# A routed expert layer on one core: three weight places, two shared chunks ahead, gathers that wait for each other

## The chip, the cores and the metric

One core of a Trainium2 chip runs the whole program. The metric is the device time of one execution in microseconds, lower is better. The program is one launch with no work on the host.

## What is computed

Four layers follow one another on x of shape [4, 1024, 256] (4096 tokens of 256 features, float32): an attention by damped waves, a feed-forward net with quantised weights, an attention in windows of 128, and a net of experts. Each is added to its input and normalised over the features. The change touches the last layer alone:

```python
scores = softmax(xt @ Wr)                     # 8 experts
topk_w, topk_idx = top_k(scores, 2)
topk_w = topk_w / (topk_w.sum(-1) + 1e-20)
out_all = einsum('etd,edh->eth', silu(xt @ Wg[e]) * (xt @ Wu[e]), Wd[e])
out = sum over the two chosen experts of out_all * topk_w
shared = (silu(x @ Sg) * (x @ Su)) @ Sd
x = layernorm(x + out + shared)
```

Wg and Wu are 256 x 512 for each expert, Wd is 512 x 256; Sg, Su and Sd have the same shapes.

## The kernel before

**Products.** A float32 operand is split into a high part that TensorE takes in one pass and the low part that is left. A product is three passes (`three`, L1604 to L1606): high by high, low by high, high by low. ScalarE mostly makes the high part by a copy, VectorE the low part by a subtraction.

**The last layer's stages.** The tokens lie in X, 128 to a row block, in 8 chunks of 512.

1. Routing. TensorE turns every chunk's rows (L1881), ScalarE copies them out of PSUM into `rx`, two buffers in turn (L592), TensorE makes the router's scores (L1889). VectorE then works through one chain over all tokens (L1402 to L1489): softmax, the best two, a place for each choice in a list sorted by expert and filled up to tiles of 128 rows, 71 tiles in all (NE). Two products on TensorE (L1915, L1916) count the places. ScalarE scales 32 pieces of a table (L642), TensorE multiplies it out (`token_table`, L1924), and VectorE writes `token_of` (L1493), the token that stands in each row of each tile. Chunk 0 of the shared expert is woven in.
2. Tiles. GpSimd fetches the tokens of a tile with an indirect DMA (`fetch`, L879) into an SBUF stage and writes four tiles at a time to a list in DRAM (`keep`, L886), which ScalarE's DMA queue brings back tile by tile (`rows`, L685). For each tile TensorE turns the rows (L1962), makes gate and up, turns the product (L1978) and makes down; ScalarE has the silu (L676), VectorE the product `hb` (L1549), and SP stores the result in DRAM (`expert_outputs`). The weights of an expert take 1.5 MB. They lie in two places by the expert's number (even, odd); GpSimd splits the next expert's weights (`split_expert`, two operations at L874 and L876) and issues its loads (`load_expert`, L900). GpSimd's order is written out by hand: which batch of fetches stands ahead of which split.
3. Last stage. When all 71 results are stored, GpSimd gathers the two results of each token: 8 indirect DMAs for each chunk, 64 in a row with no wait between them (`gather`, L922). Meanwhile TensorE is to work on shared chunks 1 to 7: turning the rows (`x_transpose`, L1909), gate and up in four parts j, then down. ScalarE has silu (L658) and the high part Hh (L664); VectorE has hb (L1521), the low part Hl (L1525), the sum with what was gathered (`gated`, L1505, which waits for the eight gathers of its chunk), the statistics (L1511, L1514) and the sum with the shared result (`added`, L1539). After its gathers GpSimd makes the scale of the layernorm (`deviation4`, L931 to L936, with a power at L934), for chunks 0 to 2, 3 and 4, 5, 6 and 7. ScalarE normalises (L650), in between its work for shared chunks 6 and 7 and behind it, and SP stores.

An engine works its instructions in order: one that waits holds up all behind it.

Of the kernel before, what the change touches and what calls it, by code (L numbers as in the profile page):

```python
# [12 lines left out]
P = 128  # L13
# [34 lines left out]
STAGES = 6  # L48

# [29 lines left out]
def build(nc, cst, xT, x, wqkvgT, wave_cols, bias_cols, coupling_rows, woutT, bout, wgu_rows, wd_rows, wqk_T, wo_rows, bo, wr, experts, out):  # L79
    ctx = ExitStack()  # L80
    with ctx:
# [11 lines left out]
        def sem(name):  # L93
# [16 lines left out]
        XD = nc.dram_tensor("tokens", [T, D], F32).ap()  # L110
        YS = nc.dram_tensor("expert_outputs", [NE * P, D], F32).ap()
# [74 lines left out]
        rx = sb("rx", [P, 2, KD, CH])  # L186
# [19 lines left out]
        place["at"] = kept + EARLY_AT  # L206
        SWh, SWl = sb("SWh", [P, EW], F32R), sb("SWl", [P, EW], F32R)
        raw_at = place["at"]
        raw = sb("raw", [P, 2, EW])
# [3 lines left out]
        columns = sb("columns", [P, P], F16)  # L213
        gate = sb("gate", [P, 2, NT])
# [7 lines left out]
        gs, hb = sb("gs", [P, 2, EH]), sb("hb", [P, 2, EH])  # L222
        heh, hel = sb("heh", [P, 2, 4, P], F32R), sb("hel", [P, 2, 4, P], F32R)
# [9 lines left out]
        EWs = sb("EWs", [P, 2 * SLOT], F32R)  # L233

        place["at"] = slot_at
# [6 lines left out]
        bigt = sb("bigt", [P, NE + 1, E])  # L242
        past = sb("past", [P, NE + 1])
        assert place["at"] <= slot_at + 4 * SLOT
# [3 lines left out]
        tile_of, row_of = sb("tile_of", [P, 2, NT], F16), sb("row_of", [P, 2, NT], F16)  # L248
        assert place["at"] <= slot_at + 8 * SLOT

        place["at"] = slot_at
        gathered = [sb(f"gathered{c}", [P, 2, 4, D]) for c in range(6)]
        place["at"] = raw_at
        gathered += [sb(f"gathered{c}", [P, 2, 4, D]) for c in range(6, NCH)]
        mv4 = sb("mv4", [P, NCH, 4, 2])
        rstd4, nmr4 = sb("rstd4", [P, NCH, 4]), sb("nmr4", [P, NCH, 4])
        d_cnt, d_rt, d_rx = sem("d_cnt"), sem("d_rt"), sem("d_rx")
        (d_ld, d_xt, d_xhi, d_xlo, d_lg, d_max, d_exp, d_oh, d_pre, d_route, d_raw, d_shi, d_slo, d_gu, d_si,
         d_hb, d_hhi, d_hlo, d_dn, d_add, d_xe0, d_xe1, e_t, e_xhi, e_xlo, e_gu, e_si, e_hb, e_ht, e_hhi, e_hlo, e_dn, e_y,
         e_st0, e_st1, w_ready, d_mv, d_rs, d_ln) = (sem("d_" + n) for n in (  # L260
            "ld", "xt", "xhi", "xlo", "lg", "max", "exp", "oh", "pre", "route", "raw", "shi", "slo", "gu", "si",
# [9 lines left out]
        d_raws = [sem("d_raw_" + n) for n in ("0", "even", "odd")]  # L271
# [26 lines left out]
        def _(sp):  # L298
# [24 lines left out]
            sp.dma_start(raw[:, 1], experts[E]).then_inc(d_raw, 16)  # L323
            sp.dma_start(wrr[:], wr).then_inc(d_ld, 16)
            sp.dma_start(raw[:, 0], experts[0]).then_inc(d_raws[0], 16)

            with sp.Fori(0, NCH) as c:
# [4 lines left out]
            sp.wait_ge(d_slo, 1)  # L332
            sp.dma_start(raw[:, 1], experts[1]).then_inc(d_raw, 16)
# [17 lines left out]
        def _(act):  # L351
# [236 lines left out]
            def rows_copied(c):  # L588
                act.wait_ge(d_rt, c + 1)
                wait(act, d_lg, c - 1)  # L590
                bank = c % 2 * 4
                act.activation(rx[:, c % 2], PS[:, bank:bank + 2], ACT.Copy).then_inc(d_rx, 1)  # L592
# [29 lines left out]
            act.wait_ge(d_raw, 16)  # L622
            act.activation(SWh[:], raw[:, 1], ACT.Copy).then_inc(d_shi, 1)
            for c in range(NCH - 2, NCH + 1):
                step_chunk(c, c % 2)
            for c in range(5, NCH):
                rows_copied(c)

            def x_high(n, h, bank):
                act.wait_ge(d_xt, n + 1)
                act.activation(DTh[:, h], PS[:, bank:bank + 2], ACT.Copy).then_inc(d_xhi, 1)
# [3 lines left out]
            x_high(0, 0, 0)  # L637
# [5 lines left out]
            act.wait_ge(d_route, 1)  # L643
            act.wait_ge(d_raws[0], 16)
            act.activation(EWs[:, 0:EW], raw[:, 0], ACT.Copy).then_inc(d_shi, 1)
# [8 lines left out]
            def shared(c, h, after=True, chunks=()):  # L654
                for j in range(4):
                    act.wait_ge(d_gu, 4 * c + j + 1)
                    wait(act, d_hb, 4 * c + j - 1)
                    act.activation(gs[:, j % 2], PS[:, 2 + 2 * (j % 2)], ACT.Silu).then_inc(d_si, 1)  # L658
                    if chunks:
                        normalise(chunks[j // 2], 2 * (j % 2), 2 * (j % 2) + 2)  # L660
                    act.wait_ge(d_hb, 4 * c + j + 1)
                    if j == 0:
                        wait(act, d_dn, 2 * c)
                    act.activation(Hh[:, j], hb[:, j % 2], ACT.Copy).then_inc(d_hhi, 1)  # L664
                if after:
                    x_high(c + 1, 1 - h, 0)
# [29 lines left out]
            shared(0, 0)  # L696
# [11 lines left out]
            act.wait_ge(d_rows, 16 * len(GROUPS))  # L708
            for i in range(4 * (NE // 4) - 3, NE):
                tile(i, i % 2, final=i == NE - 1)  # L710
            h_high_e(NE - 1, 0)
            for c in range(1, NCH - 2):
                shared(c, c % 2)
# [7 lines left out]
        def _(pool):  # L721
# [141 lines left out]
            def split_expert(e):  # L863
                if e == 1:
                    pool.wait_ge(d_raw, 32)
                else:
                    pool.wait_ge(d_raws[e % 2 + 1], 16 * (e // 2))
                if e >= 2:

                    used = pool.value_load(cum_tiles[0:1, e - 2:e - 1], min_val=1, max_val=NE)  # L870
                    pool.wait_ge(e_dn, used)
                hi, lo = (EWs[:, bass.ds(e % 2 * SLOT + i * EW, EW)].rearrange("p (n d) -> p n d", d=D) for i in range(2))
                src = raw[:, e % 2].rearrange("p (n d) -> p n d", d=D)
                pool.tensor_tensor(hi, src, zrow[:, :].unsqueeze(1).to_broadcast([P, EW // D, D]), ALU.add)  # L874
                pool.drain()
                pool.tensor_tensor(lo, src, hi.bitcast(F32), ALU.subtract).then_inc(w_ready, 1)  # L876
# [21 lines left out]
            def load_expert(e):  # L898
                pool.wait_ge(w_ready, e - 1)
                pool.dma_start(raw[:, e % 2], experts[e]).then_inc(d_raws[e % 2 + 1], 16)  # L900
# [11 lines left out]
            for e in range(2, E):  # L912
                split_expert(e)
                if e + 2 < E:
                    load_expert(e + 2)
                if e < 4:
                    gather_tokens(8 * (e - 1), min(8 * e, len(GROUPS)))
# [8 lines left out]
            def deviation4(first, end):  # L926
# [5 lines left out]
                pool.tensor_tensor(nmr4[:, chunks], zeros, mv4[:, chunks, :, 0], ALU.subtract)  # L932
                pool.drain()
                pool.tensor_tensor(rstd4[:, chunks], rstd4[:, chunks], half, ALU.pow)  # L934
                pool.drain()
# [7 lines left out]
            for chunks in ((0, 3), (3, 5), (5, 6), (6, 7), (7, 8)):  # L943
                deviation4(*chunks)

        @block.vector
        def _(dve):
# [434 lines left out]
            def x_low(n, h, bank):  # L1382
                dve.wait_ge(d_xhi, n + 1)
                dve.tensor_tensor(DTl[:, h], PS[:, bank:bank + 2], DTh[:, h].bitcast(F32), ALU.subtract).then_inc(d_xlo, 1)
# [10 lines left out]
            dve.tensor_copy(ones[:], C[:, C_ONE:C_ONE + P])  # L1395
            dve.wait_ge(d_shi, 1)
            dve.tensor_tensor(SWl[:], raw[:, 1], SWh[:].bitcast(F32), ALU.subtract).then_inc(d_slo, 1)
# [16 lines left out]
            for j, (oh, top) in enumerate(((oh1, rt[2]), (oh2, rt[3]))):  # L1414
# [10 lines left out]
                if j == 0:  # L1425

                    dve.scalar_tensor_tensor(sco[:], oh[:], -2.0, sco[:], ALU.mult, ALU.add)
                    dve.drain()
            dve.tensor_tensor(ohr[:].rearrange("p (t e) -> p t e", e=E), oh1[:], oh2[:], ALU.add).then_inc(d_oh, 1)
            dve.tensor_tensor(rt[5][:], rt[2][:], rt[3][:], ALU.add)  # L1430
# [8 lines left out]
            x_low(0, 0, 0)  # L1439
            dve.wait_ge(d_pre, 2)  # L1440
            dve.tensor_copy(tot[:], PS[:, 5, 0:NT * E].rearrange("p (t e) -> p t e", e=E))
# [4 lines left out]
            dve.tensor_tensor(slot[:], inc_[:], tot[:], ALU.subtract)  # L1446

# [5 lines left out]
            dve.tensor_tensor(slot[:], slot[:], PS[:, 4, 0:NT * E].rearrange("p (t e) -> p t e", e=E), ALU.add).then_inc(d_cnt, 1)  # L1453
# [11 lines left out]
            dve.tensor_scalar(of_tile[:], past[:], float(E - 1), None, ALU.min)  # L1465
# [7 lines left out]
            dve.tensor_copy(pos[:], posf[:]).then_inc(d_route, 1)  # L1473
# [6 lines left out]
            dve.scalar_tensor_tensor(row_of[:], tile_of[:], -float(P), posf[:], ALU.mult, ALU.add)  # L1480
            for j in range(2):
                last_ = dve.tensor_tensor(in_tile[:, j], columns[:, 0:NE].unsqueeze(1).to_broadcast([P, NT, NE]),
                                          tile_of[:, j].unsqueeze(2).to_broadcast([P, NT, NE]), ALU.is_equal)
            last_.then_inc(d_tile, 1)
            dve.drain()
# [618 lines left out]
```

## Time and profile before

| | |
|---|---|
| median of 3 runs | 1285.78 us (1284.51 to 1286.31) |
| the profiled execution's own time | 1286.44 us |
| span in its trace | 1284.6 us |
| mean granted clock of TensorE | 0.908 |
| PE busy over the span | 83% |
| routing chain, first to last of VectorE's operations | 609.5 to 644.8 us |
| tiles | 664.9 to 1078.8 us |
| last stage | 1078.8 to 1284.6 us |

The span runs from the first to the last instruction; the execution's own time has 1.84 us more around it. PE's clock has two levels, 2.4 GHz (1.00 in the rows) and 1.2 GHz (0.50). All times below count from the start of the span.

### The profile page before, as it was taken

What the parts mean: (1) busy time and instruction counts of PE and PEld (TensorE: products, weight loads), DVE (VectorE), ACT (ScalarE), POOL (GpSimd) and SP (SyncE); (2) the same over time, 40 slices, a digit from 0 to 9 for tenths busy, and PEclk for the clock granted to TensorE, in tenths of its full rate; (3) what the DMA queues carried; (4) which work ended last, traced back from release to release, by engine and by line L of the source; (5) the groups of instructions that cost most, each with busy time, mean ns of one, the idle gap of its engine ahead of it and who ended that gap; (6) DMA issues with size and microseconds to landing.
All of it is one profiled execution on the core that took longest, in us unless ns stands there. A gap on an engine that the chain in (4) does not pass through costs nothing.

```text
span 1284.6 us, 19492 instructions
## 1 busy us (share of the span) xinstructions
PE 1064.9 (83%) x6040; PEld 926.3 (72%) x6041; DVE 799.5 (62%) x1345; ACT 471.6 (37%) x820; POOL 453.8 (35%) x385
## 2 busy tenths in 40 slices
PE   5699944699999999999376884999999999316996
PEld 4477723699999989999365773788888887215886
DVE  7978898799999976885942331344444443004787
ACT  6636433244444445675331221222323232001345
POOL 3202012234455553221068277744044002771011
PEclk9999975799999999999678897999999999656998
DMA  6100100000000002112036346431311111330002
GB/s 257 50 17 1 74 0 29 1 1 1 0 0 0 1 1 103 51 34 100 0 115 197 116 149 194 148 133 53 102 53 51 55 50 54 106 104 23 1 17 115
DMA packets 40053, 82.05 MB, mean 64 GB/s; under 512 B 5826, under 2 KB 28100, under 8 KB 38596
## 3 DMA queue, kind: packets, MB, share of 16 engines
q0 software_dynamic: 9840, 36.19, 9.0%
q1 hardware_dynamic: 19652, 35.53, 7.6%
q10 hardware_dynamic: 10512, 9.70, 2.5%
q8 instruction: 29, 0.48, 0.2%
q14 instruction: 20, 0.16, 0.0%
HBM read 54.65 MB, written 26.74 MB: 63 GB/s over the span
## 4 chain that ended last, share of the span: by engine, by line
PE 50%; issue 17%; DVE 13%; DVEq 8%; POOL 5%; ACT 3%; another core or an unknown queue 2%; POOLq 1%; DMA 1%; ACTq 0%
PE PS L1604 13%; PE PS L1606 12%; PE PS L1605 12%; POOL gathered L922 5%; PE PS L1978 3%; PE PS L1728 2%; DVEq L1135 2%; DVEq L1240 2%; PE PS L1633 1%; DVE hx L1147 1%; PE PS L1962 1%; PE PS L1889 1%; PE PS L1646 1%; DVEq L1252 1%
## 5 line engine op out<-in xcount | busy, mean ns | idle before, releaser
L1549 DVE TENSOR_TENSOR hb<-PS,gs 128x512 f32<-128x512 f32 x71 | 49.1, 692 | 176.9 <-ACT gs L676 145.8
L1604 PE MATMUL PS<-EWs,xeh 128*128 x284 | 122.9, 433 | 1.2 <-DVE xel L1543 1.2
L1606 PE MATMUL PS<-EWs,xel 128*128 x284 | 114.7, 404 | 0.0
L1605 PE MATMUL PS<-EWs,xeh 128*128 x284 | 114.5, 403 | 0.0
L676 ACT ACTIVATE gs<-PS 128x512 f32<-128x512 f32 x71 | 42.5, 598 | 183.2 <-PE PS L1606 147.8
L1604 PE MATMUL PS<-WGh,bxh 128*128 128x352 f32 x256 | 88.4, 345 | 19.9 <-DVE hv L1234 13.6
L922 POOL DMA_INDIRECT gathered<-expert_outputs,pos x64 | 61.0, 953 | 116.0 <-DMA expert_outputs<-ye 96.8
L1604 PE MATMUL PS<-EWs,heh 128*128 x284 | 87.1, 307 | 16.6 <-issue 14.3
L1728 PE MATMUL PS<-WD,htf 128*128 128x256 f32 x384 | 88.5, 380 | 1.6 <-ACT htf L483 1.5
L681 ACT ACTIVATE heh<-PS 128x512 fp32r<-128x512 f32 x71 | 42.5, 598 | 122.2 <-PE PS L1978 86.0
L1605 PE MATMUL PS<-WGl,bxh 128*128 128x352 f32 x256 | 85.5, 334 | 0.0
L874 POOL TENSOR_TENSOR EWs<-raw,zrow 128x3072 fp32r<-128x3072 f32 x7 | 47.6, 6804 | 107.0 <-PE PS L1606 106.9
L1606 PE MATMUL PS<-WGh,bxl 128*128 128x352 f32 x256 | 85.3, 333 | 0.0
L1553 DVE TENSOR_TENSOR hel<-PS,heh 128x512 fp32r<-128x512 f32 x71 | 49.1, 692 | 53.6 <-ACT heh L681 45.2
L1606 PE MATMUL PS<-EWs,hel 128*128 x284 | 80.8, 285 | 0.0
L1605 PE MATMUL PS<-EWs,heh 128*128 x284 | 80.7, 284 | 0.0
L1728 PEld LDWEIGHTS PS<-WD,htf 128*128 128x128 f32 x384 | 71.2, 190 | 10.9 <-ACT htf L483 2.5
L1604 PE MATMUL PS<-DTh,SWh 128*128 128x512 f32 x128 | 55.4, 433 | 20.7 <-issue 14.3
L1604 PE MATMUL PS<-xh,WQh 128*128 128x512 f32 x128 | 53.7, 420 | 20.0 <-DVE WQl L970 13.2
L1978 PE MATMUL PS<-C,hb 128*128 128x128 f32 x284 | 47.6, 293 | 25.0 <-issue 21.1
L1604 PEld LDWEIGHTS PS<-EWs,xeh 128*128 128x128 f32 x284 | 56.0, 197 | 16.0 <-issue 1.4
L1604 PEld LDWEIGHTS PS<-WGh,bxh 128*128 128x128 f32 x256 | 50.4, 197 | 23.7 <-issue 14.8
(345 smaller groups left out, 3109.1 us busy)
## 6 DMA issues: line engine op xcount, KB each, us to landing
raw<-experts POOLq DMA_DIRECT2D x6, 1536.0 KB
expert_outputs<-ye SPq DMA_DIRECT2D x71, 128.0 KB
xe<-tokens_by_expert ACTq DMA_DIRECT2D x69, 128.0 KB
raw<-experts SPq DMA_DIRECT2D x3, 1536.0 KB, 7.3
xraw<-xT SPq DMA_DIRECT2D x8, 512.0 KB, 5.4
X<-x SPq DMA_DIRECT2D x1, 4096.0 KB, 16.9
tokens<-X SPq DMA_DIRECT2D x8, 512.0 KB, 3.0
y<-X SPq DMA_DIRECT2D x8, 512.0 KB, 2.6
```

The costliest lines, as they stand in the source:

```text
L676: act.activation(gs[:, h], PS[:, 2], ACT.Silu).then_inc(e_si, 1)
L681: act.activation(heh[:, h].rearrange("p a c -> p (a c)"), PS[:, 4 + h], ACT.Copy).then_inc(e_hhi, 1)
L874: pool.tensor_tensor(hi, src, zrow[:, :].unsqueeze(1).to_broadcast([P, EW // D, D]), ALU.add)
L922: pool.indirect_dma_start(out=gathered[c][:, j, t], out_offset=None, in_=YS, in_offset=bass.IndirectOffsetOnAxis(ap=pos[:, j, 4 * c + t:4 ...
L1135: dve.drain()
L1549: dve.tensor_tensor(hb[:, h], PS[:, 3], gs[:, h], ALU.mult).then_inc(e_hb, 1)
L1553: dve.tensor_tensor(hel[:, h].rearrange("p a c -> p (a c)"), PS[:, 4 + h], heh[:, h].rearrange("p a c -> p (a c)").bitcast(F32), ALU.subtr ...
L1604: pe.matmul(out_, wh, vh, start=first, stop=False)
L1605: pe.matmul(out_, wh, vl, start=False, stop=False)
L1606: return pe.matmul(out_, wl, vh, start=False, stop=last_)
L1728: mm = pe.matmul(PS[:, 7, i * D:(i + 1) * D], htf[:, i, k], WD[:, k], start=k == 0, stop=k == FT - 1)
L1978: t = pe.transpose(PS[:, 4 + h, j * P:(j + 1) * P], hb[:, h, j * P:(j + 1) * P], ident)
```

## The change

- **Early chunks.** Shared chunks 0 and 1 (`AHEAD`) are done during routing, 2 to 7 in the last stage. For the two, the product of gate and up stays in float32 (`hidden` on VectorE), and down is one plain float32 pass (`down_wide`) with weights that SP loads a second time, unsplit (`wide_down`, 0.5 MB).
- **Rows kept.** `rx` has six buffers. SP writes the turned rows of chunks 2 to 7 to DRAM (`transposed_kept`, L344), and ScalarE's queue loads each into `late_rows` for its chunk in the last stage (L657); TensorE's `x_transpose` is gone.
- **Weights.** Three places (`SLOTS`). A raw load lands in the low half of its place and is split where it lies. From expert 3 on, the load waits until the expert that had the place is done with its tiles (`load_expert`). The split of expert 0's low part moves ahead of the routing chain on VectorE, its high part to ScalarE's side of it (L664). `of_tile` holds place and expert together, and TensorE reads it three times for two tiles in place of four.
- **GpSimd's order.** The split of expert 1 stands ahead of the second batch of fetches, which has 8 fetches in place of 24; batches of 20, 16, 16 and 3 follow (32 and 7 before).
- **Last stage.** GpSimd waits until the eight gathers of a chunk have landed ahead of the next chunk's. The scale for chunks 0 and 1 is made between the gathers of chunks 6 and 7. ScalarE normalises chunk 0 within shared chunk 6.

```diff
@@ SP
+            def transposed_kept(c):
+                sp.wait_ge(d_rx, c + 1)
+                sp.dma_start(XTD[c], rx[:, c % RX]).then_inc(xt_kept, 16)
...
@@ ACT
+            for n in range(AHEAD):
+                x_high(n, n, rx[:, n])
             for c in range(5, NCH):
                 rows_copied(c)
...
+            act.wait_ge(d_raw, 32)
+            act.activation(hi_of[2], raw_of[2][:], ACT.Copy).then_inc(d_shi, 1)
...
+            act.wait_ge(xt_kept, 16 * (NCH - AHEAD))
+            for n in range(4 * AHEAD):
+                act.wait_ge(d_gu, n + 1)
+                wait(act, d_hb, n - 1)
+                act.activation(gs[:, n % 2], PS[:, 2 + 2 * (n % 2)], ACT.Silu).then_inc(d_si, 1)
             act.wait_ge(d_tile, 1)
...
-            shared(NCH - 2, 0, chunks=(0, 1))
-            shared(NCH - 1, 1, False, chunks=(2, 3))
-            for c in range(4, NCH - 1):
+            shared(NCH - 2, chunks=((), (), ((0, 0, 2),), ((0, 2, 4),)))
+            shared(NCH - 1, chunks=(((1, 0, 2),), ((1, 2, 4),), ((2, 0, 2),), ((2, 2, 4),)))
+            for c in range(3, NCH - 1):
                 normalise(c, 0, 4)
...
@@ POOL
             gather_tokens(0, 2)
             load_expert(2)
+            pool.wait_ge(d_raw, 48)
             split_expert(1)
-            load_expert(3)
-            pool.wait_ge(d_dn, 2)
-            gather_tokens(2, 8)
+            pool.wait_ge(d_dn, 2 * AHEAD)
+            gather_tokens(2, 4)
+            loaded(2)
+            gather_tokens(4, 9)
+            load_expert(3)
+            gather_tokens(9, 13)
+            loaded(3)
+            gather_tokens(13, 17)
+            load_expert(4)
+            loaded(4)
+            gather_tokens(17, len(GROUPS))
...
             for c in range(NCH):
                 gather(c)
-            for chunks in ((0, 3), (3, 5), (5, 6), (6, 7), (7, 8)):
-                deviation4(*chunks)
+                pool.wait_ge(d_gr[c], 16 * 8)
+                if c == NCH - 2:
+                    deviation4(0, 0, 2)
+            for n, (first, end) in enumerate(((2, 5), (5, 6), (6, 7), (7, 8))):
+                deviation4(n + 1, first, end)
...
@@ DVE
+            dve.wait_ge(d_shi, 2)
+            dve.tensor_tensor(lo_of[2], raw_of[2][:], hi_of[2].bitcast(F32), ALU.subtract).then_inc(w_ready, 1)
+            dve.wait_ge(xt_kept, 16 * (NCH - AHEAD))
...
@@ PE
+            for j in range(3):
+                gate_up(0, j)
+            places()
+            gate_up(0, 3)
...
+            down_wide(0)
+            gate_up(1, 2)
+            gate_up(1, 3)
+            token_table(0, NT // 2)
+            down_wide(1)
+            token_table(NT // 2, NT)
             x_transpose_e(0, 0)
```

How the order moves. On GpSimd, the end of the last stage's gathers (each row is a chunk's eight or a part of them; `mv` is what VectorE's statistics left, `d_gathered4` counts the landed gathers of chunk 4), before:

```order
L922 DMA gathered_203<-expert_outputs,pos 128x256 x8
L922 DMA gathered_204<-expert_outputs,pos 128x256 x8
L931 TENSOR_TENSOR rstd_206<-mv_205,C 128x12 [waits d_mv]
L932 TENSOR_TENSOR nmr_207<-zrow,mv_205 128x12
L934 TENSOR_TENSOR rstd_206<-rstd_206,C 128x12
```

and now:

```order
L965 DMA gathered_212<-expert_outputs,pos 128x256 [waits d_gathered5]
L965 DMA gathered_212<-expert_outputs,pos 128x256 x7
L974 TENSOR_TENSOR rstd_215<-mv_214,C 128x8 [waits d_mv,d_gathered6]
L975 TENSOR_TENSOR nmr_216<-zrow,mv_214 128x8
L977 TENSOR_TENSOR rstd_215<-rstd_215,C 128x8 [waits d_p_dev]
L979 TENSOR_TENSOR nmr_216<-nmr_216,rstd_215 128x8 [waits d_p_dev]
L965 DMA gathered_213<-expert_outputs,pos 128x256 x8
```

Each chunk's eight now stand behind a wait for the eight before them, and one scale has moved ahead of the last eight. On ScalarE, shared chunk 6 and the start of 7 (`Hh` is the high part that TensorE's down waits for), before:

```order
L658 ACTIVATE gs<-PS 128x512 [waits d_hb,d_gu]
L664 ACTIVATE Hh<-hb 128x512 [waits d_hb]
L633 ACTIVATE DTh<-PS 128x1024 [waits d_xt]
L658 ACTIVATE gs<-PS 128x512 [waits d_hb,d_gu]
L664 ACTIVATE Hh<-hb 128x512 [waits d_dn,d_hb]
```

and now, from part j = 1 of chunk 6:

```order
L697 ACTIVATE Hh<-hb 128x512 [waits d_hb]
L657 DMA late_rows<-tokens_transposed 128x1024 [waits d_xlo]
L691 ACTIVATE gs<-PS 128x512 [waits d_hb,d_gu]
L682 ACTIVATE X<-X,nmr_216,rstd_215 128x256 [waits d_rs]
L682 ACTIVATE X<-X,nmr_216,rstd_215 128x256
L697 ACTIVATE Hh<-hb 128x512 [waits d_hb]
```

A normalisation, which waits for GpSimd's scale (`d_rs`), now stands ahead of the third Hh of chunk 6, and the row before it loads chunk 7's rows. On VectorE, ahead of the routing chain, before:

```order
L1397 TENSOR_TENSOR SWl<-raw,SWh 128x3072 [waits d_shi]
L1402 TENSOR_REDUCE rt_179<-PS 128x32 [waits d_lg]
```

and now:

```order
L1430 TENSOR_TENSOR DTl<-rx,DTh 128x1024 [waits d_xhi] x2
L1448 TENSOR_TENSOR SWl<-shared_raw,SWh 128x3072 [waits d_shi]
L1450 TENSOR_TENSOR EWs<-raw_of_173,EWs 128x3072 [waits d_shi]
L1462 TENSOR_REDUCE rt_187<-PS 128x32 [waits d_xt_kept,d_lg]
L1464 TENSOR_TENSOR lg<-PS,rt_187 128x256
```

Two low parts and expert 0's split have moved ahead of the chain, and its first operation waits for SP's stores (`d_xt_kept`) too.

## Rows read from the trace of the kernel before

**Rows 1.** Windows: stretch, length, busy (count) of PE, PEld, DVE, ACT, POOL; clock, DMA, GB/s.

```profile
804.00:1078.80 274.80, 269.78 (x1625) 234.47 (x1623) 114.89 (x216) 79.16 (x161) 78.99 (x23) 1.00 0.24 76
...
1094.80:1171.30 76.50, 18.62 (x42) 10.73 (x41) 1.26 (x2) 1.02 (x1) 50.40 (x54) 0.54 0.32 94
...
1179.00:1275.20 96.20, 95.38 (x580) 85.02 (x578) 78.51 (x173) 42.23 (x73) 6.82 (x12) 1.00 0.07 26
```

**Rows 2.** Timeline of PE, last stage: start, length, operation, idle before it, releaser.

```profile
1122.93 0.58 PE L1605 MATMUL PS<-DTl,SWh 128*128 128x512 f32 x1 [2.22 <-issue]
```

**Rows 3.** Timeline of GpSimd, last stage: the first and the last of the 64 gathers.

```profile
1081.19 1.02 POOL L922 DMA_INDIRECT gathered<-expert_outputs,pos  x1 [96.80 <-DMA expert_outputs<-ye]
...
1160.40 0.95 POOL L922 DMA_INDIRECT gathered<-expert_outputs,pos  x1 [0.30 <-issue]
```

**Rows 4.** Timeline of ScalarE during indirect DMAs: first batch, second batch, last stage.

```profile
656.17 0.60 ACT L658 ACTIVATE gs<-PS 128x512 f32<-128x512 f32 x1 [0.90 <-PE PS L1606]
...
690.96 0.60 ACT L676 ACTIVATE gs<-PS 128x512 f32<-128x512 f32 x1 [7.21 <-issue]
...
1171.47 0.60 ACT L658 ACTIVATE gs<-PS 128x512 f32<-128x512 f32 x1 [75.00 <-remote]
```

**Rows 5.** Windows: VectorE's hb of the tiles alone (L1549), from start to start.

```profile
676.69:732.51 55.82, 4.84 (x7) 0.82 0.55 174
757.62:811.14 53.52, 3.46 (x5) 0.78 0.63 207
...
859.88:1059.14 199.26, 27.66 (x40) 1.00 0.20 65
```

**Rows 6.** Timeline of VectorE and ScalarE: routing, and the hb of tile 5 (last row).

```profile
605.91 1.02 ACT L592 ACTIVATE rx<-PS 128x1024 f32<-128x1024 f32 x1 [1.64 <-PE PS L1881]
...
609.48 0.42 DVE L1402 TENSOR_REDUCE rt<-PS 128x32 f32<-128x256 f32 x1 [12.67 <-PE PS L1889]
...
643.75 2.75 ACT L645 ACTIVATE EWs<-raw 128x3072 fp32r<-128x3072 f32 x1
...
644.56 0.23 DVE L1493 TENSOR_SCALAR token_of<-PS 128x71 int32<-128x71 f32 x1 [1.30 <-PE PS L1924]
...
716.22 0.69 DVE L1549 TENSOR_TENSOR hb<-PS,gs 128x512 f32<-128x512 f32 x1
```

**Rows 7.** Timeline of VectorE and GpSimd: two operations beside each other.

```profile
593.45 3.36 DVE L1397 TENSOR_TENSOR SWl<-raw,SWh 128x3072 fp32r<-128x3072 f32 x1
...
593.74 3.93 POOL L836 TENSOR_TENSOR crs<-crs,C 128x4 f32<-128x4 f32 x1
```

**Rows 8.** Timeline of GpSimd: the split of expert 1.

```profile
664.46 6.73 POOL L874 TENSOR_TENSOR EWs<-raw,zrow 128x3072 fp32r<-128x3072 f32 x1
672.26 6.79 POOL L876 TENSOR_TENSOR EWs<-raw,EWs 128x3072 fp32r<-128x3072 f32 x1 [1.07 <-issue]
```

**Rows 9.** DMA issues: size of each, median us from issue to landing.

```profile
tokens<-X SPq DMA_DIRECT2D x8, 512.0 KB, 3.0
...
xe<-tokens,token_of POOLq DMA_INDIRECT x2, 2.9
```

**Rows 10.** Timeline of PE and VectorE: late shared chunks.

```profile
1251.18 1.04 PE L1909 MATMUL PS<-C,X 128*128 128x128 f32 x8
1251.97 0.37 PE L1604 MATMUL PS<-SWh,Hh 128*128 128x256 f32 x1
...
1257.84 1.26 DVE L1539 TENSOR_TENSOR X<-PS,X 128x512 f32<-128x512 f32 x2
...
1273.58 1.41 DVE L1511 BATCH_NORM_STATS2 st<-X 128x6 f32<-128x256 f32 x4
...
1275.36 1.25 DVE L1539 TENSOR_TENSOR X<-PS,X 128x512 f32<-128x512 f32 x2
```

**Rows 11.** Timeline of GpSimd: the first scale, its first and last operation.

```profile
1223.16 0.21 POOL L931 TENSOR_TENSOR rstd<-mv,C 128x12 f32<-128x12 f32 x1 [61.81 <-DVE mv L1514]
...
1231.38 0.22 POOL L936 TENSOR_TENSOR nmr<-nmr,rstd 128x12 f32<-128x12 f32 x1 [0.15 <-issue]
```

More of the change, by code:

```diff
@@ L222, in build @@
         gs, hb = sb("gs", [P, 2, EH]), sb("hb", [P, 2, EH])
+        wide_down = nc.alloc_sbuf_tensor_at("wide_down", [P, EH // P * D], F32, offset=base + place["at"] + 4 * 1024)
+        inner = [nc.alloc_sbuf_tensor_at(f"inner{c}", [P, 4, CH], F32, offset=base + place["at"] - 8 * 1024 * (3 - c)) for c in range(AHEAD)]
         heh, hel = sb("heh", [P, 2, 4, P], F32R), sb("hel", [P, 2, 4, P], F32R)
@@ L232, in build @@
         slot_at = place["at"]
-        EWs = sb("EWs", [P, 2 * SLOT], F32R)
+        EWs = sb("EWs", [P, SLOTS * SLOT], F32R)
+        raw_of = [nc.alloc_sbuf_tensor_at(f"raw_of{n}", [P, EW], F32, offset=base + slot_at + 4 * (n * SLOT + EW)) for n in range(SLOTS)]
+        hi_of, lo_of = ([EWs[:, n * SLOT + i * EW:n * SLOT + (i + 1) * EW] for n in range(SLOTS)] for i in range(2))
+        place["at"] = slot_at - 8 * 1024 - 16 * 1024 - 4 * 1024
+        late_rows = sb("late_rows", [P, KD, CH])
         place["at"] = slot_at
@@ L924, in gather, with deviation4 @@
                                                 ).then_inc(d_gr[c], 16)
-            def deviation4(first, end):
+            def deviation4(n, first, end):
                 pool.wait_ge(d_mv, end)
@@ L1484, in _, with added @@
             last_.then_inc(d_tile, 1)
+            hidden(1, 2)
             dve.drain()
+            def added(c):
+                for w in range(2):
+                    dve.wait_ge(d_dn, 2 * c + w + 1)
+                    rows = X[:, 4 * c + 2 * w:4 * c + 2 * w + 2]
+                    src = PS[:, 6 + w].rearrange("p (t d) -> p t d", d=D)
+                    dve.tensor_tensor(rows, src, rows, ALU.add).then_inc(d_add, 1)
+            dve.wait_ge(x_kept, 16 * NCH)
             for q in range(4):
@@ L1570, in tile @@
                     y_out(i - 1, 1 - h)
-            shared(0, 0)
             x_low_e(0, 0)
+            added(1)
             tile(0, 0, first=True)
@@ new lines, in token_table, with down_wide @@
+                if end == NT:
+                    mm.then_inc(d_table, 1)
+            def down_wide(c):
+                wait(pe, d_add, 2 * c)
+                pe.wait_ge(d_ld, 32)
+                for j in range(4):
+                    pe.wait_ge(d_hb, 4 * c + j + 1)
+                    for w in range(4):
+                        mm = pe.matmul(PS[:, 6 + w // 2, (w % 2) * D:(w % 2 + 1) * D], inner[c][:, j, w * P:(w + 1) * P],
+                                       wide_down[:, j * D:(j + 1) * D], start=j == 0 and w % 2 == 0, stop=j == 3 and w % 2 == 1)
+                        if j == 3 and w % 2:
+                            mm.then_inc(d_dn, 1)
@@ L1943, in shared, with gate_up, down_s @@
+            def gate_up(c, j):
+                n = 4 * c + j
+                wait(pe, d_hb, n - 1)
+                for w in range(2):
+                    for k in range(KD):
+                        at = slice((w * KD + k) * EH + j * P, (w * KD + k) * EH + (j + 1) * P)
+                        mm = three(PS[:, 2 + 2 * (j % 2) + w], SWh[:, at], SWl[:, at], DTh[:, c % 2, k], DTl[:, c % 2, k], k == 0, k == KD - 1)
+                mm.then_inc(d_gu, 1)
+            def down_s(c):
                 wait(pe, d_add, 2 * c)
-                if c == 0:
-                    pe.wait_ge(d_token_of, 1)
@@ L1987, in down_e, with place_of, tile @@
                 mm.then_inc(e_dn, 1)
-            def expert_of(i):
-                e = pe.value_load(of_tile[0:1, bass.ds(i, 1)], min_val=0, max_val=E - 1)
-                return e
-            def tile(i, h, first=False, final=False):
-                e = expert_of(i)
+            def place_of(i):
+                return pe.value_load(of_tile[0:1, bass.ds(i, 1)], min_val=0, max_val=SLOTS * E - 1)
+            def tile(i, h, before=None, first=False, final=False):
+                place = place_of(i)
+                expert, at = place % E, place // E * SLOT
                 if not first:
+                    if before is None:
+                        before = place_of(i - 1)
+                        before = before // E * SLOT
                     h_transpose_e(i - 1, 1 - h)
-                pe.wait_ge(w_ready, e + 1)
-                gate_up_e(i, h, e % 2 * SLOT)
-                if not first:
-                    before = expert_of(i - 1)
+                pe.wait_ge(w_ready, expert + 1)
+                gate_up_e(i, h, at)
                 if not final:
```

309 lines of the change are left out of this document (164 added, 145 removed).

## The prediction

> **What bounds the kernel now.** The windows by stage come first [rows 1]. From 804 to 1078.8 us PE is busy 269.78 of 274.80 us at the full clock: the tiles are TensorE's own work. From 1094.8 to 1171.3 PE is busy 18.62 of 76.50 us with 42 matmuls, at a clock of 0.54, while GpSimd issues gathers. From 1179.0 to 1275.2 it is full again. So the one large hole is the stretch of the gathers. PE's timeline says how it looks [rows 2]: a matmul of 0.58 us, 2.22 us idle ahead of it, put down to "issue", that is to no semaphore; one step takes 2.80 us. GpSimd's timeline has the gathers from 1081.19 to 1160.40 [rows 3], 79.21/63 = 1.257 us apart. ScalarE shows that what TensorE has done also reaches others late [rows 4]: a silu starts at 1171.47 after 75.00 us of idleness, 10 us after the last gather is issued. The same sickness is in the second batch of fetches (690.96, 7.21 us idle), but not in the first batch, of 8, whose last silu at 656.17 has waited 0.90 us for TensorE.
>
> The tiles give its price per fetch [rows 5]. Undisturbed, 40 tiles take 199.26 us, 4.98 each. Seven tiles around the batch of 24 take 55.82 us, so 55.82 - 34.9 = 20.9 too long, 0.87 a fetch; five around the batch of 32 take 53.52, 28.6 too long, 0.89 a fetch. So what matters is indirect DMAs in long unbroken rows, and the change cuts those into shorter ones, while it makes GpSimd's whole chain longer.
>
> **Routing: later.** The chain starts at 609.48 [rows 6]. Now expert 0's high part (2.75 us there) follows the last copy of rows, which ends at 606.9, and its low part follows on VectorE (the same shape as the 3.36 us split in [rows 7]): 606.9 + 2.75 + 3.36 = 613.0. SP's six new stores also have to land; with the 512 KB of tokens at 3.0 us each [rows 9] the last comes between 612 and 619. I take 615.5, +6. In the chain stand eight products `hidden` at 0.69 us, as hb [rows 6], 5.5 in all, and one `added` at 1.26 [rows 10]; four small operations for `of_tile` and waits for TensorE, which runs at half clock there, I put at 3 to 9 and take 5.7. Together +18.5: `token_of` comes at 663 where it was 644.56. What it buys: two shared chunks are over, where before one was.
>
> **Tiles: the same.** Eight fetches from 664 end at 674.5, two stores to the list with 3.0 us of landing between bring 679; the split of expert 1, from 664.46 to 679.05 [rows 8], 14.6 us, now stands ahead of the next batch: 694. Its eight fetches take 8 x 1.257 = 10, its two stores land at 709. ScalarE needs the first of these in tile 5, and its queue is blocked until both are there; so the hb of tile 5 comes at 711, where it was 716.22 [rows 6]: 5.2 earlier, since 24 fetches with their 20.9 us of loss no longer stand there. After it come batches of 20, 16, 16 and 3. At 0.88 each for all 55 the loss is 48; if the first eight of each are free, as in the first batch, 0.88 x 28 = 24.6. Near the middle, 37, is my value, since one batch has a load of 1.5 MB right ahead of it, as both costly batches had. Before, 28.6 and about 4 (7 fetches, between nothing and 6) came after tile 5. Sum: -5.2 + 37 - 32.6 = -0.8, so the tiles end at E = 1078 instead of 1078.8, within -13 and +11. The one value load saved in two tiles I cost at nothing; PE's idle time of 5.0 us in 55 tiles [rows 1] allows 6 us at most. Loads that wait for a place are covered, as a split is needed some nine tiles later.
>
> **The last stage.** A late chunk took 1275.36 - 1257.84 = 17.5 us; its transposes, 0.8 (from 1251.18 to 1251.97), go [rows 10]: 16.7, six times. The reload of 0.5 MB is issued half a chunk ahead and lands in 3.0 us [rows 9]: hidden.
>
> The gathers become a chain. Eight issues: the last one starts 7 x 1.257 = 8.8 us after the first, its data lands 2.9 us later [rows 9], and with the wake I take 12.0 us for a chunk; 11.7 is the least, 13 if the landing counts from the end of the issue. The first starts 2.4 us after E, as before [rows 1, 3]. Chunk 6 has landed at E + 2.4 + 7 x 12 = E + 86.4. Then comes the scale for chunks 0 and 1, whose first use takes from 1223.16 to 1231.60, 8.4 us [rows 11]: E + 94.8. ScalarE needs it ahead of the third Hh of chunk 6, which TensorE, with all its work unhindered, would want at E + 4.3 x 16.7 = E + 72. **So 22 us of TensorE's losses are free, and beyond E + 95 the kernel runs undisturbed.** From there: half of chunk 6's hand-overs and down, about 8 us, and chunk 7, 16.7: PE ends near E + 119.5. VectorE wants chunk 7's gathers at about E + 109, they land at E + 94.8 + 12 = E + 106.8. The end was 1284.6 - 1275.2 = 9.4 us after PE's; two statistics, each 1275.36 - 1273.58 = 1.8 with its aggregate [rows 10], now stand ahead of the last sum, +3.6: E + 132.5.
>
> Span 1078 + 132.5 = 1210.5. The profiled execution has 1.84 us more around its span (1286.44 to 1284.6) and lies 0.66 above the median of the runs: 1210.5 + 1.84 - 0.66, **1212 us**.
>
> **What this rests on** is that PE recovers in the 2 to 3 us in which nothing is issued. For it: the batch of 8 above. Against it: after the last gather it took 10 us, from 1160.40 to 1171.3. I take the first, as it has the size of the new batches.
>
> It rests, too, on gathers that VectorE does not slow. VectorE was idle beside them before, 1.26 of 76.50 us busy [rows 1], and now has its work of the shared chunks there. One pair of rows shows the two engines beside each other [rows 7]: a power on GpSimd took 3.93 us and ended 0.9 us after the VectorE operation of 3.36 us, which reads two operands from SBUF. An indirect DMA is no power, so I take its 1.257 us as it is, and keep the other end as rival 3. The Trainium skill, in SBUF — State Buffer, section Who interferes with whom, says that a VectorE operation with two SBUF inputs contends with a GpSimd operation that reads SBUF; it infers that writing DMA descriptors is not held by it. By the first half the sum would be rival 3's, by the second it stays at 1212; rows 7 agree with the first half.
>
> **Rivals.**
>
> 1. No relief: PE stays starved through the whole chain. Last gather issued near E + 104, and pace back 10.9 us later as before: E + 115. What was left then took 1275.2 - 1171.3 = 103.9; less a chunk, 17.5, less five transposes, 4, less some 2 us of work done in the 22 us longer stretch: 80, PE ends at E + 195, the end comes at E + 208: 1286 span, 1287.5 in the runs' terms, and 1295.5 with cycles of 13. **1291**, slower. It decides if a pause doesn't clear what eight gathers leave behind; for it speaks the 10 us.
> 2. Half relief: each of the eight batches costs TensorE as fetches cost the tiles, 8 x 0.88 = 7 us, 56 in all, less the 22 that are free: +34, **1246**.
> 3. Gathers slowed by VectorE. Four Hl of 0.69 us, as hb [rows 6], and eight `gated` of about half that, some 6 of 16.7 us a chunk, each holding the issue back for its length, as the power was held [rows 7], would stretch 8.8 us of issue to 14: seven times 5.4, +38, **1250**. No row has a gather beside such work, for it or against.
> 4. Routing or tiles late by 10 to 15 us (SP's stores, the split ahead of the fetches): **1225**. It is inside my range.
>
> **How the numbers follow.** Forecast with rival 4, 1198 to 1232: 0.62. Half relief 0.16, slowed gathers 0.05, no relief 0.17. The unknowns of the forecast: E by -13 and +11, seven cycles by -2 and +7. The range takes in the forecast and rivals 2 and 3, 1198 to 1265, and leaves out no relief and the edges. 0.2%, 2.6 us, is what a measurement can tell from no change: the first three cases are faster, 0.83; no relief reaches from 1280 to 1296, of which 0.05 falls within 0.2%, 0.10 above and 0.02 below: faster 0.85, same 0.05, slower 0.10.
>
> **What would show it.** Right: eight gathers every 12 us; PE busy through most of it; ScalarE idle some 20 us before the third Hh of chunk 6, released by GpSimd's power; `token_of` near 663; last stage from about 1078. Wrong: matmuls 2.8 us apart after the second batch (rival 1), every batch with a hole in its second half (2), gathers further apart than 1.26 us (3), the first hb of tile 5 later than 720 (4).

## The result and the profile after

The changed kernel takes 1227.95 us, median of 8 runs (1222.79 to 1232.33), beside 1286.05 us for the kernel before in 8 runs; the ratio is 0.9543 (95% interval 0.9522 to 0.9563). Forecast were 1212 us in a range of 1198 to 1265. The profiled execution took 1230.45 us, with a span of 1228.7 us.

The windows by stage of the kernel after (stretch, length, busy us and instructions of each engine, clock, DMA):

```profile
core 0: us, PE busy (x) PEld busy (x) DVE busy (x) ACT busy (x) POOL busy (x), PEclk, DMA share, GB/s
727.40:760.00 32.60, 19.03 (x88) 15.67 (x86) 6.58 (x13) 4.30 (x9) 23.35 (x26) 0.74 0.55 169
832.00:1094.40 262.40, 260.28 (x1545) 224.40 (x1543) 110.91 (x207) 76.35 (x154) 61.21 (x21) 1.00 0.26 81
...
1108.90:1123.70 14.80, 14.80 (x82) 12.88 (x81) 9.88 (x17) 4.93 (x8) 8.40 (x9) 1.00 0.35 108
1123.70:1136.90 13.20, 13.20 (x78) 11.68 (x77) 11.15 (x26) 4.39 (x7) 8.99 (x8) 1.00 0.31 88
...
1174.80:1189.50 14.70, 5.23 (x35) 4.62 (x33) 1.82 (x4) 0.69 (x2) 10.02 (x13) 0.76 0.33 104
```

The starved stretch of [rows 1], 18.62 us busy in 76.50, is gone: while GpSimd gathers, PE is busy all of 14.80 and all of 13.20 us, at the full clock. What is left in the last stage is one long hole, in and behind the last window: PE's work there ends at 1180.0, and it starts again at 1191.45. A short one lies ahead of it: VectorE waits for a chunk's gathers, and PE behind it (rows below). The first window shows where starvation is left: a batch of fetches, 19.03 busy of 32.60 us.

```profile
1162.29 0.88 DVE L1586 SCALAR_TENSOR_TENSOR X<-gathered,gate,X 128x256 f32<-128x256 f32 x2 [3.09 <-DMA gathered<-expert_outputs,pos]
...
1164.36 0.49 PE L1680 MATMUL PS<-DTh,SWh 128*128 128x512 f32 x1 [2.64 <-DVE DTl L1430]
```

GpSimd's timeline has a chunk's first gather, the next chunk's first, and the scale for chunks 0 and 1; ScalarE's and PE's have the hole behind it:

```profile
1096.57 1.00 POOL L965 DMA_INDIRECT gathered<-expert_outputs,pos  x1 [126.22 <-DMA expert_outputs<-ye]
...
1108.88 1.25 POOL L965 DMA_INDIRECT gathered<-expert_outputs,pos  x1 [2.18 <-DMA gathered<-expert_outputs,pos]
...
1186.55 0.20 POOL L974 TENSOR_TENSOR rstd<-mv,C 128x8 f32<-128x8 f32 x1 [1.86 <-DMA gathered<-expert_outputs,pos]
...
1188.82 0.21 POOL L979 TENSOR_TENSOR nmr<-nmr,rstd 128x8 f32<-128x8 f32 x1
...
1189.06 1.09 ACT L682 ACTIVATE X<-X,nmr,rstd 128x256 f32<-128x256 f32 x2 [14.01 <-POOL nmr L979]
...
1191.45 0.58 PE L1680 MATMUL PS<-SWh,Hh 128*128 128x256 f32 x1 [11.42 <-DVE Hl L1607]
```

Seven cycles take 1186.55 - 1096.57 = 90.0 us, 12.85 each, each ended by a landing. The scale takes 2.5 us. ScalarE has stood still for 14.01 us, PE behind it for 11.42.

The tiles by VectorE's hb alone, from start to start, as in [rows 5]: tiles 0 to 4, then three batches of fetches (20, 16, 16), then undisturbed.

```profile
681.31:716.11 34.80, 3.46 (x5) 0.81 0.50 159
731.09:764.83 33.74, 2.07 (x3) 0.75 0.63 192
764.84:791.76 26.92, 2.06 (x3) 0.87 0.65 217
807.00:836.97 29.97, 2.08 (x3) 0.77 0.62 186
872.77:1069.61 196.84, 26.99 (x39) 1.00 0.22 71
```

Undisturbed, a tile takes 196.84/39 = 5.05 us, where it took 4.98. Around the batches three tiles take 33.74, 26.92 and 29.97 us, with 15.1 due: 18.6, 11.8 and 14.8 too long, 45 us for 52 fetches, 0.87 each. The tiles end at 1094.2, 16 us later than forecast.

### The profile page after: what moved, and what is told of

The parts are those of the page before. It is cut to its first block, busy times and chain, and to the rows that moved or that the text cites. A ratio compares the mean times of both kernels' runs of the same rounds, so it can differ in the third digit from the quotient of the medians.

```text
span 1228.7 us, 19169 instructions
## 1 busy us (share of the span) xinstructions
PE 1056.5 (86%) x5944; PEld 919.5 (75%) x5945; DVE 794.5 (65%) x1341; ACT 466.8 (38%) x812; POOL 457.4 (37%) x390
## 4 chain that ended last, share of the span: by engine, by line
PE 52%; DVE 14%; DVEq 9%; issue 8%; POOL 6%; another core or an unknown queue 5%; ACT 3%; DMA 3%; ACTq 0%; POOLq 0%
PE PS L1680 14%; PE PS L1682 13%; PE PS L1681 13%; POOL gathered L965 4%; PE PS L2051 3%; PE PS L1804 2%; DVEq L1181 2%; DVEq L1286 2%; DMA gathered<-expert_outputs,pos 2%; PE PS L1709 1%; PE PS L2002 1%; DVE hx L1193 1%; PE PS L1722 1%; DVEq L1298 1%
## 5 line engine op out<-in xcount | busy, mean ns | idle before, releaser
L1680 PE MATMUL PS<-EWs,xeh 128*128 x284 | 124.9, 440 | 2.5 <-DVE xel L1618 2.5
L965 POOL DMA_INDIRECT gathered<-expert_outputs,pos x64 | 66.7, 1043 | 158.6 <-DMA expert_outputs<-ye 126.2
L1681 PE MATMUL PS<-EWs,xeh 128*128 x284 | 115.8, 408 | 0.0
L1680 PEld LDWEIGHTS PS<-EWs,heh 128*128 128x128 f32 x284 | 54.6, 192 | 18.6 <-issue 18.6
L1680 PEld LDWEIGHTS PS<-WGh,bxh 128*128 128x128 f32 x256 | 50.4, 197 | 23.7 <-issue 14.8
L1682 PEld LDWEIGHTS PS<-EWs,xel 128*128 128x128 f32 x284 | 56.4, 198 | 11.7
```

The costliest lines, as they stand in the source:

```text
L965: pool.indirect_dma_start(out=gathered[c][:, j, t], out_offset=None, in_=YS, in_offset=bass.IndirectOffsetOnAxis(ap=pos[:, j, 4 * c + t:4 ...
L1680: pe.matmul(out_, wh, vh, start=first, stop=False)
L1681: pe.matmul(out_, wh, vl, start=False, stop=False)
L1682: return pe.matmul(out_, wl, vh, start=False, stop=last_)
```

## The experiments

Each is compared with the kernel before on the same chip. The first question is whether the wait makes the gain, or the work taken out of the last stage.

**The wait taken out (e1).**

```diff
                 gather(c)
-                pool.wait_ge(d_gr[c], 16 * 8)
                 if c == NCH - 2:
```

> The changed kernel without GpSimd's wait for eight landed gathers (the scale for chunks 0 and 1 stays ahead of the last eight). Theory, that the wait is what saves PE and nearly all of the gain: PE is starved from some 10 us after the first gather until 10 us after the 56th is issued, 70 x 1.0 us, only 14 of which lay idle already: 1275, between 1262 and 1290. Rival, that the gain comes from the work taken out of the last stage (a chunk of 17.5 us, five transposes of 0.8) and from the order of the fetches: within 8 us of 1228.

1270.47 us, ratio 0.9872 (0.9847 to 0.9896). The windows of this kernel, during and after the gathers:

```profile
1104.00:1170.00 66.00, 19.20 (x37) 9.66 (x37) 2.43 (x4) 1.23 (x2) 42.92 (x46) 0.54 0.32 93
1170.00:1206.00 36.00, 35.24 (x188) 30.39 (x187) 28.94 (x63) 11.79 (x19) 2.22 (x4) 0.90 0.10 30
```

The starved stretch is back as it was in [rows 1]. Of the gain of 58 us, 42 hang on this wait.

**The wait alone (e2), and with the scale made earlier (e3).** e2 is the kernel before with the wait:

```diff
                 gather(c)
+                pool.wait_ge(d_gr[c], 16 * 8)
```

and e3 has the first scale moved as well:

```diff
                 gather(c)
-            for chunks in ((0, 3), (3, 5), (5, 6), (6, 7), (7, 8)):
+                pool.wait_ge(d_gr[c], 16 * 8)
+                if c == 5:
+                    deviation4(0, 3)
+            for chunks in ((3, 5), (5, 6), (6, 7), (7, 8)):
```

> The kernel before with one edit: GpSimd waits after each chunk's eight gathers until they have landed. Theory: PE runs through; chunk 7 has landed 2.4 + 8 x 12.8 us after the tiles end at 1078.8, the scale for chunks 0 to 2 comes 3 to 8 us later, at about 1189, ScalarE needs it in chunk 6 and waits some 20 us; what is left after it is 1.8 chunks of 17.5 us, hand-overs of 5 and the end of 9.4: 1236, between 1228 and 1245. Rival (the gain is in the rest of the change): 1286, or slower by the 15 us of waits.

> The kernel before with the same wait, and the scale for chunks 0 to 2 made after chunk 5's gathers have landed. Theory: ScalarE no longer waits in chunk 6, PE works its seven chunks of 17.5 us through; 1078.8 + 122.5 + 4 + 9.4 = 1215, between 1210 and 1222, faster than the changed kernel with none of its other parts. Rival (the early chunks are needed for the gain): above 1228.

e2 1232.06 us, ratio 0.9556 (0.9536 to 0.9576); e3 1220.56 us, 0.9475 (0.9459 to 0.9491). One wait put into the kernel before gives nearly the whole gain; ScalarE stood for the scale in e2 for 7.97 us, not 20 (first row below). In e3 PE is busy through gathers and behind them, without the second early chunk, the third weight place or the kept rows (windows, below):

```profile
1191.61 1.09 ACT L650 ACTIVATE X<-X,nmr,rstd 128x256 f32<-128x256 f32 x2 [7.97 <-POOL nmr L936]
```
```profile
1079.00:1160.00 81.00, 77.94 (x446) 67.25 (x446) 51.91 (x103) 24.95 (x39) 48.83 (x51) 1.00 0.28 80
1160.00:1207.00 47.00, 45.19 (x275) 39.96 (x273) 39.70 (x93) 26.20 (x47) 21.88 (x28) 1.00 0.30 101
```

**The changed kernel with its scale made earlier (e4).**

```diff
-                if c == NCH - 2:
+                if c == 4:
                     deviation4(0, 0, 2)
```

> The changed kernel with the scale for chunks 0 and 1 made after chunk 4's gathers, so that ScalarE doesn't wait in chunk 6. Theory, that this wait of 14 us is the hole left in the last stage: PE idles no more there, then VectorE waits for chunk 7's gathers, landed some 105 us after the tiles end: 1217, between 1212 and 1222. Rival, that the chain of gathers sets the end whatever ScalarE does: 1224 to 1229.

1224.67 us, ratio 0.9506 (0.9470 to 0.9542), in the rival's range. The chain of gathers does set the end, but by way of ScalarE, where the rival had it do so whatever ScalarE does. ScalarE's timeline shows where the 14 us went:

```profile
1200.67 1.09 ACT L682 ACTIVATE X<-X,nmr,rstd 128x256 f32<-128x256 f32 x2 [12.21 <-POOL nmr L979]
```

This is chunk 2's normalisation, which stands within shared chunk 7; its scale is made only after the last gathers. The wait moved one chunk on. e3 has one chunk more to work before it needs the second scale, and PE stayed full.

The second question is what the wait does: does it make room by landing, or by a lower rate? And does the same hold for the fetches in the tiles?

**Fetches that land (e5, f1).** e5 stores each group of fetches before the next group is fetched, so that its fetches must have landed:

```diff
                     for n, i in enumerate(range(*GROUPS[g])):
                         fetch(stages[g % STAGES][:, n], i, d_stage[g % 2])
-                    if g > first:
-                        keep(g - 1)
-                keep(end - 1)
+                    keep(g)
```

f1 has this, the scale of e4, and the loads and splits of experts 3 to 5 between smaller batches:

```diff
...
-            gather_tokens(4, 9)
+            gather_tokens(4, 7)
             load_expert(3)
-            gather_tokens(9, 13)
+            gather_tokens(7, 9)
             loaded(3)
-            gather_tokens(13, 17)
+            gather_tokens(9, 12)
             load_expert(4)
+            gather_tokens(12, 14)
             loaded(4)
-            gather_tokens(17, len(GROUPS))
-            for e in range(5, E):
+            load_expert(5)
+            gather_tokens(14, 16)
+            loaded(5)
+            gather_tokens(16, len(GROUPS))
+            for e in range(6, E):
...
```

> The changed kernel with the same cure on the fetches of tokens: every group of (mostly) four fetches lands and is stored ahead of the next group's fetches. Theory, that unlanded indirect DMAs are what starves PE: the tiles' loss of some 46 us in the batches of 20, 16 and 16, and 7 in the second eight, falls below 12; against it stand some 10 us where the third split comes later than its tiles: 1195, between 1182 and 1208. Rival, that a fetch costs 0.9 us of PE's time however it is spaced (the batch of only eight cost 7.5 us): within 8 us of 1228, or slower.

> The same, with GpSimd's splits woven more finely between the groups (batches of 12, 8, 12, 8, 8, 7 after the second eight) and the scale for chunks 0 and 1 made after chunk 4's gathers. Theory: neither a late split nor ScalarE's wait in chunk 6: 1183, between 1172 and 1197. Rival (a price per fetch): 1217 to 1228.

e5 1215.56 us, ratio 0.9471 (0.9453 to 0.9489); f1 1191.50 us, 0.9277 (0.9248 to 0.9305). In e5 more than half of what is won is lost again: PE waits 21.4 us for splits that now come too late, where it waited for none in the changed kernel; the longer wait is 14.70 us.

```profile
825.60 0.79 PE L1678 MATMUL PS<-EWs,xeh 128*128 x1 [14.70 <-POOL EWs L906]
```

f1 mends that, and most of the price of 0.9 us per fetch is gone: from the hb of tile 6, at 716.02, to that of tile 70, at 1049.94, 64 tiles take 333.9 us, 5.22 each, 0.17 more than undisturbed ones: some 0.2 us for each of the 55 fetches.

**Sixteen for each wait (e7), and gathers spread out (e6, e8, e9).** e7 waits after every second chunk. e6, e8 and e9 have no wait for landing. e6 puts a small operation and a drain behind each gather, e8 two small operations into places of their own (below), e9 one:

```diff
...
+                        for n in range(2):
+                            pool.tensor_tensor(apart[:, 16 * c + 4 * t + 2 * j + n], zrow[:, 0:4], zrow[:, 0:4], ALU.add)
...
-                pool.wait_ge(d_gr[c], 16 * 8)
```

> The changed kernel with the wait after every 16 gathers in place of 8. Theory, that PE starves from the 8th to 10th unlanded gather on: each of the four batches loses some 8 us in its second half, the chain is 8 us shorter, 14 us of loss are free: 1238, between 1230 and 1252. Rival, that any wait that lets the gathers land will do: 1219, the chain's 8 us less.

> The changed kernel with no wait for landing, but a small operation and a drain on GpSimd, some 0.34 us, behind each gather: eight gathers again take some 12.7 us, but there is never a moment with none in flight. Theory, that what is in flight must run empty: starved as without the wait, 1262 to 1290. Rival, that only the mean rate of issue matters: within 8 us of 1228.

> The changed kernel without the wait for landing, with two small operations of GpSimd into separate places (no drain) behind each gather, 0.3 us in all: the same mean rate as with the wait, some 12.5 us for eight, and never a moment with none in flight. Theory, that what is in flight must run empty: starved as without the wait, 1262 to 1295. Rival, that the mean rate of issue matters: within 8 us of 1228.

> The changed kernel without the wait for landing and with one small operation behind each gather: some 1.42 us from gather to gather where two of them made 1.48 and more, and none 1.26. Theory, that a backlog builds whenever gathers are issued faster than they are worked off, and that 1.26 is just too fast: PE runs through, the chain is shorter than with the wait: 1219, between 1210 and 1228. Rival, that 1.42 is still too fast (the batches of 16, with a pause to each, also had 1.42 on the mean and starved): PE late from the second or third chunk on, 1240 to 1270.

| run, one execution each | us | from gather to gather, us | PE during the gathers |
|---|---|---|---|
| e1, no wait | 1270.47 | 1.25 | starved |
| e9, one operation | 1257.96 | 1.34 | starved |
| e7, wait after 16 | 1259.43 | 1.25, and 3.5 after 16 | starved from the second half of the first batch |
| e8, two operations | 1235.16 | 1.48 to 2.74, 1.69 on the mean | full to 1140, then 5.4 us of waits for VectorE |
| changed kernel, wait after 8 | 1227.95 | 1.25, and 3.1 to 5.2 after 8 | full |
| e6, operation and drain | 1354.04 | mostly 3.5 | full, then waits for VectorE, which waits for the gathers |

(The times of e1 and the changed kernel are medians.) e8 decided against the theory as I had put it: in flight there is never nothing, and PE runs through. The windows of e8, of e9 and of e7, and the second gather of e6:

```profile
1094.80:1140.00 45.20, 45.20 (x247) 39.43 (x248) 27.87 (x51) 16.04 (x25) 39.09 (x76) 1.00 0.38 110
```
```profile
1089.00:1106.00 17.00, 17.00 (x98) 14.74 (x96) 6.76 (x9) 5.88 (x9) 14.81 (x25) 1.00 0.40 118
1106.00:1164.00 58.00, 19.68 (x63) 14.33 (x63) 7.94 (x14) 3.68 (x6) 50.71 (x87) 0.67 0.37 106
```
```profile
1096.40:1107.00 10.60, 10.60 (x54) 9.01 (x53) 4.15 (x6) 3.69 (x6) 8.16 (x9) 1.00 0.47 138
1107.00:1177.00 70.00, 39.92 (x144) 30.02 (x144) 17.09 (x33) 8.04 (x12) 45.99 (x48) 0.67 0.34 100
```
```profile
1096.95 1.02 POOL L965 DMA_INDIRECT gathered<-expert_outputs,pos  x1 [2.53 <-issue]
```

e9's gathers are 0.14 us closer than e8's closest. It runs well for 17 us, 13 gathers, and then falls into the hole. e7's theory had the place right and the loss too small: it forecast some 32 us, and in the second window alone PE is idle for 30 of 70.00 us and has a clock of 0.67 in the rest. The 1.42 us on the mean over sixteen did not help, since the trouble begins inside the sixteen. So what counts is how fast gathers are issued, and for how many on end. My reading, which fits all these runs but is not shown by itself: something is worked off more slowly than 1.34 us each and at least as fast as e8's 1.69 on the mean, and PE suffers once some 8 to 13 gathers have been issued too fast on end. By it the wait after 8 works because it comes before that point. The changed kernel's mean with its waits, from the first gather to the 56th, is 1.58 us, so no run tells whether its pauses or just this mean keeps PE going. Which queue holds them, and why TensorE's instructions and its signals to other engines are what suffers, no run shows. e6 missed its own aim: its drain held GpSimd 2.3 to 2.5 us a gather, so that the spacing was mostly 3.5 us and the chain too long by far.

**The kernel before with nothing but pacing (f2, f3).** f2 is e3 with the storing of e5 and the splits of experts 2 to 4 moved (batches of 20, 16, 16 and 11 behind the first eight). f3 takes the storing of e5 out again and puts two small operations behind each fetch:

```diff
...
+                for n in range(2):
+                    pool.tensor_tensor(apart[:, 2 * i + n], zrow[:, 0:4], zrow[:, 0:4], ALU.add)
...
```

> The kernel before (one shared chunk ahead, two weight places, transposes by TensorE) with nothing but waits and their places: the wait for eight gathers and the scale for chunks 0 to 2 after chunk 5, as in the run before, and the fetches landing group by group, with its splits moved between batches of 20, 16, 16 and 12. Theory, that waits make the whole gain and the rest of the change gives nothing: tiles from 671 to 1042, then 137 us: 1180, between 1170 and 1195, no slower than the paced version of the changed kernel (1191.5). Rival, that two chunks ahead and three places are worth their 15 to 20 us once the waits are gone: above 1200.

> The paced version of the kernel before (1178.5), but its fetches no longer wait for their landing: two small operations stand behind each fetch, about 1.5 us apart, and groups are stored one group late as in the kernel before. Theory, that the rate of issue alone starves PE: the tiles lose no more than the 16 us they lose with the waits, and GpSimd is sooner done: 1172, between 1160 and 1183. Rival, that in the tiles, where stores to the list, rows and weights share the way, the fetches must also land: a loss of 0.5 us and more per fetch in the batches of 16 and 20, 1190 to 1215.

f2 1178.45 us, ratio 0.9163 (0.9122 to 0.9204); f3 1166.87 us, 0.9131 (0.9091 to 0.9171). Their intervals overlap; the traces tell them apart. Seventy tiles by hb in f2, then in f3:

```profile
671.82:1036.35 364.53, 48.38 (x70) 0.99 0.36 116
```
```profile
669.77:1023.59 353.82, 48.39 (x70) 1.00 0.37 120
```

At 4.98 us a tile 348.6 are due: f2 loses 15.9 us, f3 5.2, where the kernel before lost some 54. The fetches too need no landing, only 0.25 us more from one to the next. By the ratios f3 takes 4.3% less than the changed kernel (0.9131/0.9543 = 0.957), and of its parts it has only the wait for eight gathers, an earlier scale and smaller batches of fetches, besides its own two small operations.

## Why the prediction was right, and where it missed

- **What bounds the kernel, and that pauses give PE back its time:** right. The reason given, that PE recovers in the 2 to 3 us in which nothing is issued, fits the eights of the last stage; e8 showed that a full stop isn't needed, and that a slower mean does as well.
- **Routing:** `token_of` at 666.4 instead of 663, +3.4. Its parts came as worked out: the chain's first operation at 617.03 (615.5), released by SP's last store. It is no clear miss: the experiments on the changed kernel leave the routing as it is, and their `token_of` came between 661.4 and 667.3.
- **Tiles: the step that failed.** "if the first eight of each are free, as in the first batch, 0.88 x 28 = 24.6. Near the middle, 37, is my value". The first eight of a batch are not free: 45 us for 52 fetches, 0.87 each, at the upper end of what I had worked out. The second batch of eight, issued from 697.69 on, shows it alone: the silu of tile 4 is late, and PE, which needs the hb behind it (707.03), stands for 3.29 us.

```profile
706.40 0.60 ACT L712 ACTIVATE gs<-PS 128x512 f32<-128x512 f32 x1 [5.70 <-remote]
...
707.86 1.07 PE L2051 MATMUL PS<-C,hb 128*128 128x128 f32 x4 [3.29 <-issue]
```

  Tile 5 came at 716.1 instead of 711, 5 us, of which 3.4 are the routing's. The later batches cost 8 more than forecast, and the slower tile, 0.07 us on 65, another 4.5. Together they are about the 16 us by which the tiles ended late, nearly the whole miss. I had read the first batch of the kernel before as free from one silu at 656.17 [rows 4]; its work was a shared chunk, not tiles. Why eight gathers cost next to nothing in the last stage and eight fetches do among tiles wasn't tried by itself; tiles have their stores and rows on the way as well.
- **Last stage:** forecast 132.5 us from the end of the tiles to the end, measured 1228.7 - 1094.2 = 134.5. Counted from E, the end of the tiles, the scale was forecast at E + 94.8 and came at 1189.03, E + 94.8; but two sizes were off and cancel: a cycle took 12.85 us (12.0), and the scale 2.5, where [rows 11] had 8.4. That they cancel is luck. The scale was mis-sized by a reading: in the kernel before a drain stood ahead of its power, and GpSimd was idle there for 5.39 us; the change has a wait for a semaphore in its place (`d_p_dev`), which the sum left out. The power's row, before and now:

```profile
1228.92 2.31 POOL L934 TENSOR_TENSOR rstd<-rstd,C 128x12 f32<-128x12 f32 x1 [5.39 <-issue]
```
```profile
1186.99 1.68 POOL L977 TENSOR_TENSOR rstd<-rstd,C 128x8 f32<-128x8 f32 x1
```

- **ScalarE's wait in chunk 6:** there, as forecast, at 14 us instead of 22. The forecast had TensorE want the third Hh at E + 72, after 4.3 chunks. But down needs it only after all four parts of gate and up and half of down, that is after 4.8 chunks or E + 81; PE ran dry at 1180.0, E + 86. The wait was not needed to hide much: PE lost 2.64 us to a late landing (1164.36, above), with its granted clock at 0.77 from 1162.5 to 1170, and waited for none before.
- **Rival 4**, routing or tiles late by 10 to 15 us, 1225, is the one whose time came, but for another cause. Its own causes (SP's stores, the split ahead of the fetches) make up the 5 us of tile 5 at most; its sign, a tile 5 later than 720, did not show (716.1). The rest is the fetches' price and the slower tile.
- **Rival 1 and 2** did not come; e1 shows rival 1's stretch when the wait is gone. **Rival 3** was real but small: 64 gathers took 1043 ns on the mean where the page of the kernel before has 953, 5.8 us in all. VectorE's low part of the rows, whose two inputs lie in SBUF, stands beside the longest ones:

```profile
1126.43 1.22 DVE L1430 TENSOR_TENSOR DTl<-late_rows,DTh 128x1024 fp32r<-128x1024 f32 x1
...
1126.66 1.80 POOL L965 DMA_INDIRECT gathered<-expert_outputs,pos  x1 [0.30 <-issue]
```

  The Trainium skill, SBUF — State Buffer, section Who interferes with whom, holds that such an operation contends with GpSimd's reads, and infers that descriptors are not held. The trace agrees with the first; a gather of 1.80 us beside 1.22 us of VectorE, 0.85 longer than one alone, speaks against the second here, unless it was the gather's reading of `pos` from SBUF that was held; no run separates the two.
- What the prediction did not ask was what the other parts are worth. e4 against e3 on one chip, 1224.67 and 1220.56, and f1 against f2, ratios 0.9277 and 0.9163, say: nothing or less, as they stand. A part of that is the chain: e4 and f1 still have ScalarE stand 12.2 us for the second scale, since a chunk less is left to work beside the gathers, and another place for that scale was not tried. Two chunks ahead cost the routing 21.9 us (`token_of` at 666.4 instead of 644.6) for one chunk of 16.7 and five transposes of 0.8 saved.

## What to carry to other kernels

When an engine stands still for no semaphore ("issue") while GpSimd issues indirect DMAs on end, space the issues before anything else is moved: two small operations (0.25 us) behind each, or a wait after each eight, gave here what a large rearrangement did not. Then look at what the chain of spaced DMAs ends in, and give each of its consumers its own place late in its engine's order: a scale made earlier helped only where the next scale wasn't waited for in the same way. A price per item that is measured in two batches is worth more than the one batch that seems free.

## What the runs showed of the hardware

- Indirect DMAs of 128 rows of 1 KB issued 1.25 or 1.34 us apart starved TensorE after some 8 to 13 of them (e7, e9); at 1.48 to 2.74 us, 1.69 on the mean, they didn't (e8). Among tiles a silu already came late, after 5.70 us of idleness, within a batch of eight.
- A drain on GpSimd behind an indirect DMA took 2.3 to 2.5 us (e6), and GpSimd was idle for 5.39 us at the first drain behind the 64 gathers of the kernel before, 63 us after the last of them was issued.
- An indirect DMA's issue of 0.95 us grew to 1.80 beside one VectorE operation of 1.22 us with two inputs in SBUF (changed kernel).
- The undisturbed tile went from 4.98 to 5.05 us with one value load fewer in two tiles; what took the 0.07 us was not tried.
